# Routing of a chunk spread over four attention steps instead of two

### What is the reference?

```python
h = _layernorm(x) * (1 + ca) + sa
x = x + ga * attention(h, ...)
h = _layernorm(x) * (1 + cb) + sb
# the experts
logits = jnp.einsum('nd,ed->ne', h, Wg)
top_logits, top_idx = jax.lax.top_k(logits, 2)
top_w = jax.nn.softmax(top_logits, axis=-1)
u = jax.nn.gelu(jnp.einsum('nd,ehd->neh', h, W1) + b1, approximate=False)
all_out = jnp.einsum('neh,edh->ned', u, W2) + b2
x = x + gb * jnp.sum(jnp.take_along_axis(all_out, top_idx[:, :, None], 1) * top_w[:, :, None], 1)
```

### What does the change do?

What VectorE did at b = 1 is split: the sorting of the logits and the difference of the two best (rank) stay there, the search of the indices and the marks of the chosen experts (choose) go to b = 2. TensorE's count and VectorE's placement (take_places, settle) go from b = 2 to b = 3, ScalarE's exponential of the difference (weigh) from b = 1 to b = 2, and the sends from b = 3, 0, 1 to b = 0, 1, 2 of the next chunk. After the last step GpSimd thus has eight sends of chunk 5 left instead of five.

```diff
 # ScalarE, step
                 if b == 1 and routed(c):
                     rows_of(c - BEHIND)
+                if b == 2 and routed(c):
                     weigh(c - BEHIND)
 # GpSimd
-            SENDS = {3: (0, 1, 2), 0: (3, 4, 5), 1: (6, 7)}
+            SENDS = {0: (0, 1, 2), 1: (3, 4, 5), 2: (6, 7)}
 
             def sends(c, b):
-                turn = c - 1 if b < 2 else c
-                if routed(turn):
+                if c > 0 and routed(c - 1):
                     for i in SENDS.get(b, ()):
-                        send(turn - BEHIND, i)
+                        send(c - 1 - BEHIND, i)
...
             gate(NT - 1, 3)
-            sends(NC, 0)
-            sends(NC, 1)
+            for b in range(B - 1):
+                sends(NC, b)
 # VectorE, step
-                if b == 2 and routed(c):
+                if b == 3 and routed(c):
                     take_places(c - BEHIND)
                 statistics(n)
                 if b == 1 and routed(c):
+                    rank(c - BEHIND)
+                if b == 2 and routed(c):
                     choose(c - BEHIND)
-                if b == 2 and routed(c):
+                if b == 3 and routed(c):
                     settle(c - BEHIND)
...
-            def choose(g):
+            def rank(g):
 
                 until(dve, s["c_l"], g + 1)
                 for b in range(B):
                     dve.max(m8[:, b, :], lg[:, b, :]).then_inc(s["c_m8"], 1)
                 until(dve, s["c_m8"], g * 4 + 4)
                 dve.tensor_tensor(gap[:, :], m8[:, :, 1], m8[:, :, 0], ALU.subtract).then_inc(s["c_gap"], 1)
+
+            def choose(g):
+
                 for b in range(B):
                     dve.max_index(i8[:, b, :], m8[:, b, :], lg[:, b, :]).then_inc(s["c_i8"], 1)
...
             take_logits(NC - 2)
+            rank(NC - 2)
             choose(NC - 2)
...
             take_logits(NC - 1)
+            rank(NC - 1)
             choose(NC - 1)
 # TensorE, step
-                if b == 2 and routed(c):
-                    until(pe, s["vp"], 2 * n + 4)
+                if b == 3 and routed(c):
+                    until(pe, s["vp"], 2 * min(n + 2, NT))
                     places(c - BEHIND)
...
-                    if routed(c) and b == 2:
+                    if routed(c) and b == 3:
                         until(pe, s["c_cnt"], c - BEHIND + 1)
                     front_vp(n + 2, (b + 2) % B)
```

### What did one profiled run look like?

One profiled execution on the slowest core, in us unless ns is written; L12 is line 12 of the kernel. 1 busy time (PEld: TensorE's weight loads), 2 busy tenths in 40 slices (PEclk: granted clock), 3 DMA queues, 4 the chain that ended last, 5 costly groups with the idle time before them and its releaser, 6 DMA issues.

```text
span 645.0 us, 15362 instructions
## 1 busy us (share of the span) xinstructions
PE 519.4 (81%) x3955; PEld 377.2 (58%) x3956; DVE 476.3 (74%) x1597; ACT 296.7 (46%) x843; POOL 382.5 (59%) x554
## 2 busy tenths in 40 slices
PE   4486959999899899899899999941169999999900
PEld 3143635666566566566556566631169999999900
DVE  7838746898889889888898998723537666666638
ACT  1142434656455555455555555422126565565500
POOL 2212334666568668668768678476716666666645
PEclk9577886999799799798898999775569999999955
DMA  9000070000001001001000010000212222222176
GB/s 303 21 8 9 10 302 9 18 10 18 10 17 35 17 18 35 18 22 31 18 22 30 18 31 30 10 33 13 84 47 73 62 66 70 66 65 70 50 199 192
DMA packets 40732, 34.81 MB, mean 54 GB/s; under 512 B 6381, under 2 KB 37584, under 8 KB 40288
## 3 DMA queue, kind: packets, MB, share of 16 engines
q1 hardware_dynamic: 31696, 23.10, 12.5%
q0 software_dynamic: 4320, 8.47, 3.8%
q10 hardware_dynamic: 4656, 2.53, 1.3%
HBM read 18.72 MB, written 11.61 MB: 47 GB/s over the span
## 4 chain that ended last, share of the span: by engine, by line
PE 35%; DVE 27%; POOL 18%; issue 15%; DMA 2%; POOLq 1%; DVEq 1%; ACT 0%; SPq 0%
PE S L1253 11%; POOL expert_out L731 11%; PE PA L1233 6%; PE O L1272 3%; PE O L1269 3%; POOL expert_in L665 3%; DVE nst L980 2%; PE PV L1237 2%; POOL seen_p L730 2%; DVE Pm L894 2%; DVE sm L849 2%; DVE mx L842 2%; DVE state L902 1%; DVE kf L870 1%; PE M L1315 1%
## 5 line engine op out<-in xcount | busy, mean ns | idle before, releaser
L578 ACT ACTIVATE Pm<-S,smallt 128x128 f32<-128x128 f32 x284 | 81.2, 369 | 75.1 <-PE S L1407 75.1
L1253 PE MATMUL S<-qeo,kT 32*128 32x256 f32 x512 | 98.9, 433 | 15.0 <-DVE Pm L894 15.0
L894 DVE TENSOR_TENSOR Pm<-S,cst 128x512 f32<-128x512 f32 x128 | 82.2, 682 | 18.0 <-PE S L1253 17.7
L1253 PEld LDWEIGHTS S<-qeo,kT 32*128 32x128 f32 x512 | 64.5, 199 | 52.7 <-issue 24.5
L731 POOL DMA_INDIRECT expert_out<-kp,state x71 | 73.8, 1040 | 36.3 <-issue 36.3
L1407 PE MATMUL S<-zT_all 128*128 128x128 f32 x568 | 77.0, 280 | 0.0
L1407 PEld LDWEIGHTS S<-zT_all 128*128 128x128 f32 x568 | 70.7, 196 | 0.3
L612 POOL TENSOR_TENSOR k<-ex,rk 128x256 f32<-128x256 f32 x32 | 20.3, 633 | 75.1 <-DVE rk L854 55.2
L1137 DVE COPY zT_all<-w1T 128x512 f32 x71 | 30.5, 430 | 39.1 <-PE S L1407 35.2
L1272 PE MATMUL O<-Pm,vs 128*17 128x128 f32 x1024 | 56.3, 294 | 0.0
L682 POOL TENSOR_TENSOR gg<-av,ps_ 128x256 f32<-128x256 f32 x32 | 23.3, 728 | 48.5 <-DVE av L882 48.5
(11 more groups left out here) (224 smaller groups left out, 1244.7 us busy)
## 6 DMA issues: line engine op xcount, KB each, us to landing
state<-expert_in SPq DMA_DIRECT2D x71, 65.0 KB
kp<-k SPq DMA_DIRECT2D x32, 112.0 KB, 2.1
x_all<-in_x_dram SPq DMA_DIRECT2D x8, 256.0 KB, 6.5
w1T<-in_W1T_dram SPq DMA_DIRECT2D x1, 2048.0 KB, 9.1
w2T<-in_W2T_dram SPq DMA_DIRECT2D x1, 2048.0 KB, 14.5
y_all<-expert_out SPq DMA_DIRECT2D x8, 256.0 KB, 4.7
w1T<-expert_out SPq DMA_DIRECT2D x8, 256.0 KB, 5.3
out_dram<-x_all ACTq DMA_DIRECT2D x8, 256.0 KB, 2.7
```

Source lines behind the costliest of these rows:

```text
L578: act.activation(hT[:, u % 2, k, :], S[u % 2][:, k * P:(k + 1) * P], ACT.Gelu, bias=smallt[:, bass.ds(e * 4 + k + SM_B1, 1)]).then_inc(s[" ...
L894: dve.tensor_tensor(Pm[:, 4 * j:4 * j + 4, :], S[j % 2][:, :].rearrange("p (h i) -> p h i", i=P), mask, ALU.mult).then_inc(s["pm"], 1)
L1253: ins = pe.matmul(S[j % 2][:, half_ * 256:(half_ + 1) * 256], kT[r:r + 32, half_, :], qeo[r:r + 32, b % 2, half_, :, :], start=True, stop= ...
```

### How long did it take before?

| what | before |
|---|---|
| median of 3 runs | 649.04 us (643.5 to 651.26) |
| the profiled execution's own time | 646.87 us |
| its span | 645.0 us |
| granted TensorE clock, mean | 0.865 of full speed |
| busy, PE | 519.4 us (81%) |
| busy, DVE | 476.3 us (74%) |
| busy, POOL | 382.5 us (59%) |
| busy, ACT | 296.7 us (46%) |

### Faster or slower?

Faster: a run takes 0.78% less time than it did.

The change takes 644.11 us in the median of 16 runs, against 650.08 us for the kernel before in as many runs beside it: a ratio of 0.9922, with a 95% interval of 0.9892 to 0.9951. By the ratio the change saves 5 us: that is within 2%, and the interval lies clear of 1. The profiled execution took 643.98 us by its own time.

What follows compares the result with a forecast made beforehand. No single engine bounds the attention steps; a chain of waits between TensorE and VectorE does. From 649 us, 3.5 us saved in the steps and the last chunk and 2.4 us lost at the end give about 648 us, range 641 to 655.

Steps and rivals of the forecast that it cites:

- the sum: Whole kernel: 649 us before, less 3.5 us in the attention steps, plus 2.4 us at the end, about 648 us.
- What routing adds to VectorE at the end of a step makes TensorE wait: Attention steps: TensorE's scores, VectorE's work and the next masks form the waiting chain; TensorE stands 2.14 us at b = 1.
- The fall of b = 1 to about 10.65 us, by 1.56 us: Step b = 1: without the index search and marks, 1.56 us, it falls from 12.21 to about 10.65 us.
- No work disappears. The stand of TensorE, and the lower clock behind it, move one step on: Steps b = 2 and 3: the slowdown only shifts, giving about 12.3 us at b = 2 and 12.2 us at b = 3.
- Its total for b = 1 to 3: The three steps b = 1, 2 and 3 together: about 35.2 us, against 35.27 us before.
- The allowance of 0.4 us a chunk for a shorter stand ahead of b = 0: Before each chunk's first step: TensorE waits 0.4 us less, about 2.5 us over six chunks.
- The end: After the last gate: eight sends, 9.84 us, instead of five stand ahead of the norm products, ending 2.4 us later.
- The way to the slower side: Attention: one more lower-clock step per chunk, 1.83 us each, 11 us over six; about 662 us; chance 0.06 for over 2% slower.

Runs made afterwards that it cites:

- second set: The whole change unaltered, run again beside the kernel with no sends at b = 1: 644.29 us, ratio 0.9877 to the kernel before.
- the first profile of the old order: The kernel before the change, nothing altered: 650.08 us in the median; its chunks 2 to 6 had 15.07 us of TensorE idle time.
- the second: Kernel before with the change in the last chunk alone, so chunks 2 to 6 keep the old order: 650.05 us, ratio 1.0051; those chunks took 239.06 us.

### Why the prediction came out in its range, with steps of its sum wrong

The forecast was 648 us, 641 to 655, within 2% of the kernel before; 644.11 us was measured, 5 us below the kernel before by the ratio of 0.9922 where the sum had 1 us. The range also holds the 650.08 us of the kernel before, so that lying in it says little of the sum.

**The main cause.** The change made the time shorter because the index search no longer stands at the end of the step after the chunk's first one (b = 1 of b = 0 to 3), where TensorE waits for VectorE's masks, but one step later (b = 2), where TensorE is often late itself. With the search alone put back the kernel took 647.93 us, a ratio of 1.0018 (0.9983 to 1.0052) to the kernel before, where the whole change has 0.9922 and, in a second set, 0.9877. That interval leaves room for 1.1 us of gain without the search. In chunks 2 to 6 (routing begins in chunk 2, and chunk 7 is the last) TensorE then stood for 11.75 us at b = 1 and for 0.00 at b = 2; with the whole change for 5.14 and 2.94 us. In all the search at the old place costs 6.1 us there by the profiles, 4.7 us of it TensorE's idle time. With only the sends moved the kernel took 649.22 us, 1.0004.

**"What routing adds to VectorE at the end of a step makes TensorE wait": right, but a path was missing.** At b = 1 TensorE stood most: 10.0 of the 15.1 us that it stood in chunks 2 to 6 before the change. Only 2.8 us of that were waits for the masks, as the forecast had it; 6.9 us were waits for a copy by ScalarE (oT), which stood behind the exponential of the difference, and this one behind VectorE's sorting. The forecast doesn't name the exponential, which the change also takes out of b = 1. With it moved and the search put back, TensorE stood for the 11.75 us named above, nearly all of it for the masks. So the search has its part by a run; that the gain needs the exponential's move too is read from the rows, and no run left the exponential alone at b = 1.

**The fall of b = 1 to about 10.65 us, by 1.56 us: right in chunk 2 alone.** There, where nothing is sent, it fell from 12.01 to 10.49 us. In chunks 3 to 6 it fell by 0.75 to 1.18 us, in chunks 3 to 5 to 11.5 to 11.7 us. There a third send at b = 1 delays GpSimd's products of the keys until they meet the last two operations of VectorE's statistics: the last takes 0.73 to 0.74 us instead of 0.16 in chunks 3, 5 and 6, and the one ahead of it 0.71 us instead of 0.17 in chunk 4. The last one had met them at b = 3 before. With the sends taken out of b = 1 that step fell to 10.5 to 11.0 us in chunks 3 to 5. So the sends cost this by a run; that they do it by this meeting is read from the rows.

**"No work disappears. The stand of TensorE, and the lower clock behind it, move one step on": this step failed.** The stand did not move whole: in chunks 2 to 6 TensorE stood for 11.6 us instead of 15.1, at b = 1 4.9 us less, at b = 2 1.2 us more and at b = 3 0.2 us more. And in chunks 3 to 5 the lower clock stayed at b = 2, with a mean of 0.76 to 0.78. The sum took b = 2 at full clock with the search on the path, about 12.3 us, and b = 3 with a slowed TensorE, about 12.2 us; in chunk 5 they took 13.36 and 11.41 us. Its total for b = 1 to 3, 35.2 us, lies between the two profiles of the change in that chunk, 36.27 and 34.80 us (35.33 before, cut in the same way), which differ by the clock: one chunk can't tell. At b = 3 the placement also found room that the sum had not seen: with the sends gone from there, and nothing else changed, the step fell from 10.85 to 10.24 us in chunk 5.

**The allowance of 0.4 us a chunk for a shorter stand ahead of b = 0: too small, and in the wrong place.** Chunks 2 to 6 are 4.3 us shorter against the first profile of the old order and 7.1 us against the second (236.3 and 239.1 to 232.0 us), 0.9 to 1.4 us a chunk. But at b = 3, ahead of b = 0, TensorE stood for 3.3 us in these five chunks before and 3.5 us after; what it gained, it gained at b = 1. Without this allowance the sum would have come to 650.4 us, slower than the kernel before. So that it pointed to the faster side was luck.

**The end: the cost was there, but not the loss.** The sum had the eight sends instead of five end 2.4 us later and the last chunk 1 us shorter. The stretch from the last gate to the norm products is 3.8 us longer, and the last chunk 3.3 us shorter; the two together, to the end of the last send, cost 0.4 us where the sum had 1.4. Of the 3.3 us, 1.2 us is TensorE's idle time at b = 3, where three sends no longer stand ahead of the last gate, and 1.2 us that at b = 1, less 0.6 us at b = 2. The other 1.5 us is TensorE's busy time, which grows with the lower clock and was 32.5 to 35.4 us in this chunk over all profiles, so that part is luck. The change in the last chunk alone gave a ratio of 1.0051 (1.0007 to 1.0094): no gain comes from there.

**The way to the slower side** (the lower clock in one more step of every chunk, 662 us) did not come: TensorE's busy time in chunks 2 to 6 was 220.4 and 220.2 us, against 221.2 and 224.6 us in the old order.

What stays open is why the lower clock comes in one step and not in the next. Its place differed between two profiles of the same kernel, and it is there in chunks 2 to 6 of every run.

### What carries over to other kernels?

Moving work between steps of a pipeline need not be a zero sum: compare, step by step, which engine is late, and put an engine's movable work into the step in which that engine waits. Look also for work of a third engine that waits for the moved result, as the exponential did here. Judge by an engine's idle time over many steps, as a single step's length changes with the clock from run to run. And when sends or other work on GpSimd move, look for what they now meet on VectorE: the cost moves with them.

### What did the runs show of the hardware?

A VectorE operation of 0.16 us, the last of the statistics, took 0.73 to 0.75 us in step b = 3 of all five chunks 2 to 6 before the change, where GpSimd's product of the keys starts beside it, and 0.16 us there after the change. It ended with the product, not later in proportion to the overlap: at b = 1 of chunk 3 after the change it ran from 212.80 to 213.54 us and the product from 212.87 to 213.51. The Trainium skill, page "SBUF — State Buffer", section "Who interferes with whom", says that a tensor_scalar of VectorE in a two-port mode and a GpSimd instruction lock each other out of a shared pair of ports for a whole instruction. The trace agrees in that the held operation is a tensor_scalar, and in that it ended 0.03 us behind the product; whether it ran in a two-port mode, no run here shows.

The granted clock fell after a step in which TensorE had been idle for little of the time. With the sends taken out of b = 1, TensorE stood for 0.60 us of 10.64 at b = 1 of chunk 2, and the mean at b = 2 was 0.86; in the change's own profile it stood for 0.45 us of 10.49 there, and the clock stayed at 1.00, though nothing is sent in chunk 2 of either kernel. A mean between the two levels of 1.2 and 2.4 GHz is that of a step partly at the lower one. With the same matmuls, step b = 3 of the change kept TensorE busy for 10.38 us at 1.00, 11.91 us at 0.86 and 14.78 us at 0.67; the last two are the same step, in chunk 2, of the two profiles of one kernel.
